# Order of the first layer's steps: experts a state ahead, VectorE's steps a state behind TensorE's

## The chip, the cores and the metric

One core of a Trainium2 chip. The metric is the device time of one execution in microseconds; the kernel before was timed three times (1878.56 us median, 1876.0 to 1883.16).

## The reference

Four layers, each `x = x + attn(norm(x)) * silu(ffn(norm(x)))`, on x of 4 sequences of 512 tokens, width 128. What matters here is layer 0 and its joint with layer 1:

```python
# layer 0, first half: a selective scan, inner width 256, 16 states
xz = x @ in_proj_w.T + in_proj_b              # x_part, z
x_conv = silu(causal depthwise conv(x_part))  # 4 taps
A = -exp(A_log); dt = softplus(x_conv @ dt_w.T + dt_b)
h = exp(dt*A)*h + dt*B_t*x_t                  # for each of the 16 states
y = sum over states of h*C_t, + D*x_conv
branch = (y * silu(z)) @ out_w.T + out_b
# layer 0, second half: 8 experts, width 512, top 2 of a gate, all computed
mixture = sum over e of weight_e * (gelu(x @ w1[e] + b1[e]) @ w2[e] + b2[e])
# layer 1: causal attention of 16 heads, layer norm, and 4 gated experts of width 704
```

## The kernel before, in words

All engines follow one list of steps, made on the host by `flow()`: `first_layer`, then `causal_alone`, `causal_beside_rope`, and so on. Each engine's block walks the list and does its part of each step, in that order, so the list sets the order on every engine; engines meet only at semaphores.

Layer 0 takes its four sequences b of 512 tokens one after the other. In a sequence there are 16 **states** s (steps `("s", 0, b, n)`, n = 16 b + s). For each:
- VectorE multiplies dt*x by the row B (L1946, two halves of 128x512), runs the scan of both halves (L1952) and multiplies by the row C (L1959);
- TensorE adds the first half's product into a PSUM bank by a matmul with the identity (`added`, L1086), a state later; GpSimd adds the second half (L2315);
- ScalarE makes exp(dt*A) for two states at a time (`da`, L1624).

Between the states TensorE and ScalarE work on the experts: 32 chunks of 128 hidden units for each sequence, two for each state. Step `f` of number k does on TensorE `expert_up(k)` (L1049, two matmuls of 128x512) and `expert_down(k-1)` (L1059, eight of 128x128), on ScalarE the Gelu (L1535, two). After four chunks an expert is whole: `sc` scales it on ScalarE (L1545, four pieces) and frees the PSUM bank, and `ac` adds it to the mixture on TensorE (L1120). The down matmul that begins the next expert waits for `sc`:

```python
if n and n % 4 == 0:
    pe.wait_ge(q[0, "y_free"], n // 4 + 1)
```

The head of the next sequence is spread over the states by the table `HEAD0_AT`: projections (`hx`), convolution (`cv`, L1073), `xv` (L2150 or L2147, as `zs`), the router (`gate`: TensorE L1007, VectorE's top two from L1801 on; `ge` an Exp on ScalarE; `cw` the weights), dt (`dt`, L1092), B and C rows (`br`), `mb0` (the weights turned on TensorE, L1115, and copied by VectorE, L1849), the softplus `hl` (ScalarE L1606 to L1608, Abs, Exp, Ln) and `ds` (VectorE L1936, L1937: dt and dt*x). The tail of the previous sequence is spread by `TAIL0_AT`: `yg` (y times silu(z), VectorE L2172, L2174), `op` (the out projection, TensorE L1106, and VectorE's sum of the bias, L1963), `cb` (the combination and moments), `nm` (norm) and `tr` (turned for the next layer). At s = 1 of a sequence TensorE starts the sum in the bank that `yg` has read (`skipped`, L1081), so it waits for `yg`.

ScalarE's functions lie in tables: Gelu in one, Exp and Tanh in one, Ln in one; the compiler puts a load (ACT_TABLE_LOAD) at every change. The two Gelus of each second state and the Exps of `da` alternate.

At the end of layer 0, `first_layer` puts in the first head items of layer 1 (`follow`: q, k, gate, weights, v), and `causal_alone` begins layer 1: score units `a` (VectorE's maxima L2096, L2088) woven with expert chunks `f` (TensorE L1014, L1017; ScalarE L1552; VectorE L1860, L1866).

## Time and profile before

| what | value |
|---|---|
| median of 3 runs | 1878.56 us |
| profiled execution: its own time, its span | 1880.91 us, 1879.1 us |
| TensorE busy, mean granted clock | 1542.9 us (82%), 0.867 |
| VectorE, ScalarE, GpSimd busy | 1148.0, 1059.4, 207.9 us |

The span is cut below into stages: before 48 us the head of sequence 0, to 162, 271, 380 and 473 the states of the four sequences, to 505 the joint with layer 1, and the rest (layers 1 to 3). A granted clock of 1.00 is 2.4 GHz, 0.50 is 1.2 GHz.

### The profile page before, as it was taken

To read this page: it belongs to the slowest core of one execution; us is meant where nothing else is said; L and a number is where in the kernel's file an instruction comes from. 1 tells how busy PE (TensorE), PEld (TensorE's weight loads), DVE (VectorE), ACT (ScalarE), POOL (GpSimd) and SP (SyncE) were. 2 spreads that over 40 slices of the span, in tenths; PEclk is the share of its full clock that TensorE was granted. 3 is DMA by queue.
4 is the path that set the end of the run, shared out by engine and by line. 5 is a ranking of instruction groups with operands and counts; after the bars stand their busy time and mean duration, and the time that the engine had idled before them with its cause. 6 is when DMAs were issued, how large, how long until landed. Compare 5 with 4: busy or idle time off the path is not lost. (4 is left out here: it accounts for less than half of the span.)

```text
span 1879.1 us, 24050 instructions
## 1 busy us (share of the span) xinstructions
PE 1542.9 (82%) x8656; PEld 778.9 (41%) x8656; DVE 1148.0 (61%) x2283; ACT 1059.4 (56%) x1786; POOL 207.9 (11%) x152
## 2 busy tenths in 40 slices
PE   5998989988699688977889778897577787878886
PEld 2555556555355344433434334343232242323442
DVE  4789989999764853456544665334535576665422
ACT  4787778866124146733566335665564435666585
POOL 1333342423000000000000000000000000001003
PEclk9899999999899799978998788987666777787898
DMA  5433232343301120113002030000350412021002
GB/s 167 123 72 76 74 85 68 88 140 101 107 19 51 45 58 18 50 36 96 25 1 63 23 101 19 18 1 16 107 124 10 138 57 80 12 79 30 24 2 73
DMA packets 91622, 116.30 MB, mean 62 GB/s; under 512 B 10096, under 2 KB 71536, under 8 KB 91120
## 3 DMA queue, kind: packets, MB, share of 16 engines
q1 hardware_dynamic: 89808, 110.05, 21.2%
q0 software_dynamic: 1696, 4.72, 0.9%
q8 instruction: 69, 1.13, 0.3%
q14 instruction: 49, 0.40, 0.1%
HBM read 83.27 MB, written 31.46 MB: 61 GB/s over the span
## 5 line engine op out<-in xcount | busy, mean ns | idle before, releaser
L1664 ACT ACTIVATE scratch<-ps 128x1024 f32<-128x1024 f32 x288 | 287.2, 1021 | 203.4 <-PE ps L1283 75.2
L2096 DVE TENSOR_REDUCE neg_max<-ps 128x2 f32<-128x1024 f32 (+2 forms) x224 | 234.9, 1068 | 131.5 <-PE ps L1233 130.0
L1653 ACT ACTIVATE ps<-ps 128x512 f32<-128x512 f32 x256 | 150.1, 586 | 98.1 <-PE ps L1279 97.6
L1313 PE MATMUL ps<-scratch,values 128*32 128x512 f32 (+3 forms) x1344 | 180.1, 624 | 16.2 <-ACT scratch L1664 10.1
L1952 DVE TENSOR_TENSOR_SCAN scratch<-scratch 128x512 f32<-128x512 f32 x128 | 159.5, 1285 | 3.6 <-ACT scratch L1624 3.5
L1860 DVE SCALAR_TENSOR_TENSOR gated<-tanh,ps 128x512 f32<-128x512 f32 x88 | 60.4, 686 | 137.3 <-ACT tanh L1552 137.1
L1552 ACT ACTIVATE tanh<-ps 128x512 f32<-128x512 f32 x88 | 52.3, 594 | 158.3 <-PE ps L1014 158.0
L1049 PE MATMUL ps<-xnt,weights_even 128*128 128x512 f32 x256 | 126.2, 615 | 7.4 <-ACT gated L1535 6.6
L2276 POOL TENSOR_SCALAR variance_eps<-mean_var 128x4 f32<-128x4 f32 x20 | 5.3, 264 | 1009.1 <-DVE mean_var L1780 1009.1
L1014 PE MATMUL ps<-xnt,weights_odd 128*128 128x512 f32 x176 | 109.4, 707 | 0.0
L1017 PE MATMUL ps<-xnt,weights_odd 128*128 128x512 f32 x176 | 98.0, 640 | 6.9 <-DVE values L2078 6.9
L2109 DVE COPY head_out<-ps 128x512 f32<-128x512 f32 x48 | 33.0, 687 | 109.6 <-PE ps L1313 109.6
L1036 PE MATMUL ps<-weights_odd,hidden 128*128 128x128 f32 x640 | 95.5, 294 | 0.0
L1233 PE MATMUL ps<-scratch 52*128 52x256 bf16 (+7 forms) x704 | 94.8, 338 | 0.0
L1036 PEld LDWEIGHTS ps<-weights_odd,hidden 128*128 128x128 f32 x640 | 81.9, 199 | 30.2 <-issue 28.3
L2315 POOL TENSOR_TENSOR weights_odd<-weights_odd,scratch 128x512 f32<-128x512 f32 x32 | 73.5, 2298 | 170.0 <-DVE scratch L1959 169.6
L1279 PE MATMUL ps<-scratch 48*128 48x512 bf16 x256 | 61.7, 454 | 36.5 <-ACT ps L1653 25.0
L2315 POOL TENSOR_TENSOR scratch<-scratch 128x512 f32<-128x512 f32 x32 | 67.8, 2120 | 131.8 <-DVE scratch L1959 131.7
L1049 PEld LDWEIGHTS ps<-xnt,weights_even 128*128 128x128 f32 x256 | 50.6, 199 | 74.3 <-issue 65.2
L1283 PE MATMUL ps<-scratch 48*128 48x512 bf16 x256 | 57.1, 448 | 29.6 <-DVE neg_max L2096 15.1
L1086 PE MATMUL ps<-scratch,consts 128*128 128x512 f32 x128 | 71.2, 639 | 12.2 <-DVE scratch L1959 12.2
L1959 DVE TENSOR_TENSOR scratch<-scratch 128x512 f32<-128x512 f32 x128 | 80.7, 669 | 0.0
(328 smaller groups left out, 2860.7 us busy)
## 6 DMA issues: line engine op xcount, KB each, us to landing
scratch<-state_rows SPq DMA_DIRECT2D x64, 512.0 KB, 4.8
scratch<-parts_scratch SPq DMA_DIRECT2D x288, 96.0 KB, 2.4
parts_scratch<-weights_even SPq DMA_DIRECT2D x168, 128.0 KB, 2.4
weights_odd<-in_l SPq DMA_DIRECT2D x8, 519.5 KB, 6.3
weights_even<-in_l SPq DMA_DIRECT2D x1, 4096.0 KB, 15.6
weights_odd<-in_l SPq DMA_DIRECT2D x1, 4096.0 KB, 13.6
parts_scratch<-gated SPq DMA_DIRECT2D x15, 128.0 KB, 2.4
slots_scratch<-head_out SPq DMA_DIRECT2D x5, 256.0 KB, 5.0
```

The source lines that it names most:

```text
L1014: pe.matmul(ps[:, UP, :], W(l, "w1")[:, P * f:P * (f + 1)], tokens(b), start=True, stop=True)\
L1017: pe.matmul(ps[:, MI, :], W(l, "w3")[:, P * f:P * (f + 1)], tokens(b), start=True, stop=True)\
L1036: mm = pe.matmul(ps[:, YB, P * j:P * (j + 1)], buf[lo:lo + n, P * j:P * (j + 1)], W(l, "w2")[lo:lo + n, P * src:P * (src + 1)], start=(one ...
L1049: pe.matmul(ps[:, up_bank(0, n), :], W(0, "w1")[:, P * f:P * (f + 1)], tokens(n // NF[0]), start=True, stop=True).then_inc(q[0, "up_ready" ...
L1233: mm = pe.matmul(place(col + c0, c1 - c0), lhs, stack_of(l, b, 1 + turn)[p0:p0 + KA[l], s, c0:c1], start=False, stop=True, skip_group_chec ...
L1313: mm = pe.matmul(ps[32 * i:32 * i + 32, PV, q0:q0 + n], (vx[b % 2] if l == 3 else vx[l - 1])[:, c, VW * h:VW * h + 32], grain(l, b, s)[:, ...
L1653: ins = act.activation(bank, bank, ACT.Exp, accum_out=dens[:, j, h:h + 1])
L1664: act.activation(dst, src, ACT.Exp).then_inc(q[l, "exp_done"], 1)
L1952: dve.tensor_tensor_scan(hs[:, g, :], da[n % RING][:, g, :], ub[:, g, :], 0.0, ALU.mult, ALU.add)\
L1959: tt(hc[n % 3][:, g, :], hs[:, g, :], bc_rows[n % RING][:, 1, :], ALU.mult).then_inc(q[0, "hc_ready"], 1)
L2096: ins = dve.tensor_reduce(dst, ps[:, base:base + 2, col:col + n], AX.X, ALU.max, negate=True)
L2315: pool.tensor_tensor(y1[b % 2], y1[b % 2], hc[n % 3][:, 1, :], ALU.add)\
```

## The change

The order of layer 0's steps, and the waits, banks and step names that go with it.
- `f` runs a state further ahead: two are done before the first state, and state n carries f(n+2) in place of f(n+1). `sc` goes from even to odd states, `ac` from odd to even ones; `da` stays at even ones, so it now stands between an expert's last Gelu and its `sc`.
- VectorE's part of the router becomes a step of its own, `gd`, a state after TensorE's `gate`, and `ge` follows one later; TensorE's `mb0` goes one state later, VectorE's copy is `mc`, a state after it; VectorE's bias sum is `ob`, a state after `op`.
- The last state is put behind the last experts' steps, VectorE's parts of layer 1's q and k (`qs`) between the tail's steps, and the last sequence's `nm` and `tr` behind layer 1's values and two first chunks.

```diff
@@ HEAD0_AT, TAIL0_AT, HEAD0_FIRST @@
-            6: (("xv", 0),), 7: (("gate", 0), ("zs", 0)), 8: (("ge", 0), ("dt", 0)), 9: (("dt", 1), ("cw", 0)),
-            10: (("br", 0), ("mb0", 0)), 12: (("hl", 0),), 13: (("ds", 0),)}
-TAIL0_AT = {0: ("yg",), 1: ("op",), 3: ("cb",), 5: ("nm",), 6: ("tr",)}
-HEAD0_FIRST = [("hx", c) for c in range(4)] + [("cv", 0), ("cv", 1), ("gate", 0), ("hz", 0), ("xv", 0), ("zs", 0),
+            6: (("xv", 0),), 7: (("gate", 0), ("zs", 0)), 8: (("gd", 0), ("dt", 0)), 9: (("ge", 0), ("dt", 1)),
+            10: (("cw", 0), ("br", 0)), 11: (("mb0", 0),), 12: (("mc", 0), ("hl", 0)), 13: (("ds", 0),)}
+TAIL0_AT = {0: ("yg",), 1: ("op",), 2: ("ob",), 3: ("cb",), 5: ("nm",), 6: ("tr",)}
+HEAD0_FIRST = [("hx", c) for c in range(4)] + [("cv", 0), ("cv", 1), ("gate", 0), ("gd", 0), ("hz", 0), ("f", 0), ("xv", 0), ("zs", 0),
@@ first_layer @@
-    out += [("da", 0, 0, 0), ("f", 0, 0, 0)]
+    out += [("da", 0, 0, 0), ("f", 0, 0, 1)]
...
+            if n == STATES - 1:
+                out += [("fl", 0, b, STATES), ("ac", 0, b, EXPERTS - 2), follow[0], ("sc", 0, b, EXPERTS - 1),
+                        ("ac", 0, b, EXPERTS - 1), follow[1]]
             out.append(("s", 0, b, n))
...
-            if s % 2 == 0 and n:
-                out.append(("sc", 0, (n // 2 - 1) // E0, n // 2 - 1))
-            out.append(("f" if n + 1 < STATES else "fl", 0, (n + 1) // NST, n + 1))
+            if s % 2 == 1 and n + 1 < STATES:
+                out.append(("sc", 0, (n // 2) // E0, n // 2))
+            if n + 2 < STATES:
+                out.append(("f", 0, (n + 2) // NST, n + 2))
...
-            elif s % 2 == 1 and n > 1 and (s != 3 or not b):
+            if s % 2 == 0 and n and (s != 2 or not b) and n + 2 < STATES:
                 out.append(("ac", 0, (n // 2 - 1) // E0, n // 2 - 1))
...
-    out += [follow[0], ("sc", 0, b, EXPERTS - 1), ("ac", 0, b, EXPERTS - 1), follow[1], ("tg", 0, b, 0), ("yg", 0, b, 0), ("op", 0, b, 0)]
-    out += follow[2:3] + [("cb", 0, b, 0)] + follow[3:4]
-    out += [("nm", 0, b, 0), ("tr", 0, b, 0)]
-    return out + follow[4:]
+    out += [("tg", 0, b, 0), ("qs", 1, 0, 0), ("yg", 0, b, 0), ("op", 0, b, 0), ("qs", 1, 0, 1)]
+    return out + [("ob", 0, b, 0), follow[2], ("cb", 0, b, 0)] + follow[3:]
@@ causal_alone @@
+    units = weave(a, chunks(0, 0, 7))
+    early = [item for item in units if item[0] == "f"][:2]
+    units = [item for item in units if item not in early]
+    out = early + [("nm", 0, NB - 1, 0)] + units[:4] + [("tr", 0, NB - 1, 0)] + units[4:] + [("mx", 1, 0, 0)] + chunks(0, 7, 9)
@@ up_bank @@
-            return (1, 2, UP)[f % 3] if l == 0 else UP
+            return (UP, 2, 1)[f % 3] if l == 0 else UP
@@ TensorE, "f" of layer 0 @@
                             pe.wait_ge(s_experts, 16)
+                            pe.wait_ge(q[0, "head_seen"], 3)
+                            pe.wait_ge(xnt_ready[before[l]], NB + 1)
+                        if n == 1:
                             pe.wait_ge(q[0, "head_seen"], HEAD0_USES)
-                            pe.wait_ge(xnt_ready[before[l]], NB + 1)
@@ VectorE: mc, ob, qs and gd do what mb0, op, q and gate did @@
-                    elif what == "mb0":
+                    elif what == "mc" or what == "mb0" and l:
                         mixture_weights(l, b)
...
+                    elif what == "ob":
                         branch0(b)
...
-                    elif what == "q":
+                    elif what == ("qs" if (l, b) == (1, 0) else "q"):
...
-                    elif what == "gate":
+                    elif what == ("gate" if l else "gd"):
                         gates(l, b, NPROJ[l] * (b + 1) - (l == 1))
```

How it moves the instructions, at three places (the line numbers of the changed kernel are 9 to 12 higher).

VectorE in sequence 0 around the router of sequence 1 (logits, top values), before and then now:

```order
L1959 TENSOR_TENSOR scratch<-scratch 128x512 x2
L1801 TENSOR_TENSOR logits<-ps,weights_even 128x4x8
L1808 MAX top_values<-logits 128x8 x4
L1812 MAX_INDEX top_index<-top_values,logits 128x8 x4
L1817 TENSOR_TENSOR gate_small<-top_values 128x4
L1819 CAST top_index_f<-top_index 128x32
L2147 SCALAR_TENSOR_TENSOR scratch<-weights_odd,scratch 128x1024
L1946 TENSOR_TENSOR scratch<-weights_odd,scratch 128x512 x2
L1952 SCALAR_TENSOR_TENSOR scratch<-scratch 128x512 x2
```

```order
L1970 TENSOR_TENSOR scratch<-scratch 128x512 x2
L2158 SCALAR_TENSOR_TENSOR scratch<-weights_odd,scratch 128x1024
L1957 TENSOR_TENSOR scratch<-weights_odd,scratch 128x512 x2
L1963 SCALAR_TENSOR_TENSOR scratch<-scratch 128x512 x2
L1970 TENSOR_TENSOR scratch<-scratch 128x512 x2
L1812 TENSOR_TENSOR logits<-ps,weights_even 128x4x8
L1819 MAX top_values<-logits 128x8 x4
L1823 MAX_INDEX top_index<-top_values,logits 128x8 x4
L1828 TENSOR_TENSOR gate_small<-top_values 128x4
L1830 CAST top_index_f<-top_index 128x32
```

The router's five rows stood right behind state 7 (with the head's `zs`, L2147); now state 8 comes first.

ScalarE in sequence 0 around the softplus (Abs, Exp, table, Ln: L1606 to L1608) of sequence 1, before and then now; `scratch` is exp(dt*A), `queries_keys` the scaled expert, `gated` and the other names Gelus:

```order
L1624 ACT_TABLE_LOAD
L1624 ACTIVATE scratch<-weights_odd,small_l 128x512 x4
L1606 ACTIVATE weights_odd<-scratch 128x1024
L1607 ACTIVATE weights_odd<-weights_odd 128x1024
L1608 ACT_TABLE_LOAD
L1608 ACTIVATE weights_odd<-weights_odd 128x1024
L1535 ACT_TABLE_LOAD
L1535 ACTIVATE gated<-ps,weights_even 128x512
L1535 ACTIVATE heads_out<-ps,weights_even 128x512
L1614 ACTIVATE scratch<-weights_odd,weights_even 128x512
L1545 ACTIVATE queries_keys<-ps,combine 128x128 x4
L1535 ACTIVATE values<-ps,weights_even 128x512 x2
```

```order
L1635 ACT_TABLE_LOAD
L1635 ACTIVATE scratch<-weights_odd,small_l 128x512 x4
L1617 ACTIVATE weights_odd<-scratch 128x1024
L1618 ACTIVATE weights_odd<-weights_odd 128x1024
L1619 ACT_TABLE_LOAD
L1619 ACTIVATE weights_odd<-weights_odd 128x1024
L1556 ACTIVATE queries_keys<-ps,combine 128x128 x4
L1546 ACT_TABLE_LOAD
L1546 ACTIVATE values<-ps,weights_even 128x512 x2
L1625 ACTIVATE scratch<-weights_odd,weights_even 128x512
L1546 ACTIVATE hidden<-ps,weights_even 128x512 x2
L1635 ACT_TABLE_LOAD
```

Before, a pair of Gelus came right behind the Ln and the scaled expert after them; now the scaled expert comes first, and the Gelus that stood there are ahead of the Exps (two rows above the first one shown).

VectorE at the end of layer 0 (`queries_keys` and `weights_even` are layer 1's q and k parts, `values` memsets), before and then now:

```order
L2058 CAST weights_even<-queries_keys 128x512
L2059 TENSOR_TENSOR queries_keys<-queries_keys,weights_even 128x512
L2060 CAST weights_even<-queries_keys 128x512
L2061 TENSOR_TENSOR weights_even<-queries_keys,weights_even 128x512
L2172 TENSOR_TENSOR scratch<-scratch 128x512
L2174 TENSOR_TENSOR scratch<-ps,scratch 128x512
L2163 MEMSET values 128x704
L2164 MEMSET values 128x704
L1963 TENSOR_TENSOR branch<-ps,weights_even 128x512
```

```order
L2184 TENSOR_TENSOR scratch<-scratch 128x512
L2186 TENSOR_TENSOR scratch<-ps,scratch 128x512
L2174 MEMSET values 128x704
L2175 MEMSET values 128x704
L2069 CAST weights_even<-queries_keys 128x512
L2070 TENSOR_TENSOR queries_keys<-queries_keys,weights_even 128x512
L2071 CAST weights_even<-queries_keys 128x512
L2072 TENSOR_TENSOR weights_even<-queries_keys,weights_even 128x512
L1974 TENSOR_TENSOR branch<-ps,weights_even 128x512
```

The memsets and the four rows of the second part now stand between the y times z rows (L2172, L2174) and the bias sum (L1963).

## Rows read from the trace of the kernel before

**Rows 1.** Busy time by stage: the states of sequence 1 and of sequence 3

```profile
core 0: us, PE busy (x) PEld busy (x) DVE busy (x) ACT busy (x) POOL busy (x), PEclk, DMA share, GB/s
162.00:271.00 109.00, 102.58 (x447) 62.76 (x446) 98.69 (x144) 84.10 (x133) 41.72 (x18) 0.97 0.32 77
...
380.00:473.00 93.00, 82.08 (x375) 51.11 (x374) 88.53 (x109) 60.86 (x100) 26.50 (x18) 0.96 0.41 119
```

**Rows 2.** VectorE's waits in the states' stretch, 48:473 (engine, line, releaser: total us, times, longest)

```profile
DVE branch L1963 <- PE ps L1106: 12.2, 3, 4.2
...
DVE logits L1801 <- PE ps L1007: 8.2, 3, 3.3
DVE scratch L1936 <- ACT weights_odd L1608: 4.4, 2, 2.2
DVE combine_t L1849 <- PE ps L1115: 4.1, 3, 1.5
DVE scratch L1952 <- ACT scratch L1624: 3.5, 2, 2.8
```

**Rows 3.** TensorE's timeline, sequence 1 (start, us, operation, [idle before <- releaser])

```profile
161.54 1.29 PE L1081 MATMUL ps<-weights_odd 128*128 128x512 f32 x2 [1.95 <-DVE scratch L2174]
162.62 1.91 PE L1086 MATMUL ps<-scratch,consts 128*128 128x512 f32 x2
164.32 2.58 PE L1049 MATMUL ps<-xnt,weights_even 128*128 128x512 f32 x4
...
172.03 1.02 PE L1086 MATMUL ps<-scratch,consts 128*128 128x512 f32 x2
172.89 1.88 PE L1049 MATMUL ps<-xnt,weights_even 128*128 128x512 f32 x4
...
176.39 1.02 PE L1065 MATMUL ps<-xnt,weights_even 128*128 128x512 f32 x2
...
219.22 1.12 PE L1086 MATMUL ps<-scratch,consts 128*128 128x512 f32 x2 [0.92 <-DVE scratch L1959]
...
252.01 1.13 PE L1049 MATMUL ps<-xnt,weights_even 128*128 128x512 f32 x2 [2.21 <-ACT gated L1535]
254.22 1.87 PE L1059 MATMUL ps<-weights_even,gated 128*128 128x128 f32 x8 [1.09 <-ACT queries_keys L1545]
...
257.63 1.23 PE L1086 MATMUL ps<-scratch,consts 128*128 128x512 f32 x2
...
270.91 1.43 PE L1081 MATMUL ps<-weights_odd 128*128 128x512 f32 x2 [2.11 <-DVE scratch L2174]
```

**Rows 4.** ScalarE's timeline at the softplus of sequence 2 (columns as in rows 3)

```profile
240.99 0.69 ACT L1535 ACTIVATE tanh<-ps,weights_even 128x512 f32<-128x512 f32 x1 [0.17 <-PE ps L1049]
241.69 1.28 ACT L1624 ACT_TABLE_LOAD   x1
242.99 2.56 ACT L1624 ACTIVATE scratch<-scratch,small_l 128x512 f32<-128x512 f32 x4
...
248.90 1.06 ACT L1608 ACTIVATE weights_odd<-weights_odd 128x1024 f32<-128x1024 f32 x1
...
253.03 1.14 ACT L1545 ACTIVATE queries_keys<-ps,combine 128x128 f32<-128x128 f32 x4
```

**Rows 5.** The line L1946 in 48:473: shortest, median and longest duration in ns

```profile
L1946 DVE TENSOR_TENSOR scratch<-scratch x64: 659/682/1758, 154.6 to 467.5; 128x512 f32<-128x512 f32 x64
```

**Rows 6.** TensorE's timeline before the first states

```profile
29.36 5.28 PE L1092 MATMUL ps<-weights_odd,weights_even 128*128 128x512 f32 x8 [3.16 <-DVE weights_odd L2150]
...
49.70 2.07 PE L1129 MATMUL ps<-weights_even,combine_t 8*128 8x128 f32 x8 [10.01 <-DVE combine_t L1849]
```

**Rows 7.** VectorE's timeline at the joint of the first two layers

```profile
483.42 0.69 DVE L1963 TENSOR_TENSOR branch<-ps,weights_even 128x512 f32<-128x512 f32 x1 [2.42 <-PE ps L1106]
...
497.94 0.88 DVE L2078 COPY values<-ps 128x128 f32<-128x128 f32 x4 [3.91 <-PE ps L1190]
...
501.18 0.69 DVE L1860 SCALAR_TENSOR_TENSOR gated<-tanh,ps 128x512 f32<-128x512 f32 x1 [1.23 <-ACT tanh L1552]
```

More of the change, by code:

```diff
@@ L400, in first_layer @@
             n = NST * b + s
+            if n == STATES - 1:
+                out += [("fl", 0, b, STATES), ("ac", 0, b, EXPERTS - 2), follow[0], ("sc", 0, b, EXPERTS - 1),
+                        ("ac", 0, b, EXPERTS - 1), follow[1]]
             out.append(("s", 0, b, n))
             if n == 0:
-                out += [("mb0", 0, 0, 0), ("mb1", 0, 0, 0)]
-            if s % 2 == 0 and n:
-                out.append(("sc", 0, (n // 2 - 1) // E0, n // 2 - 1))
-            out.append(("f" if n + 1 < STATES else "fl", 0, (n + 1) // NST, n + 1))
+                out.append(("mb0", 0, 0, 0))
+            if n == 1:
+                out.append(("mc", 0, 0, 0))
+            if n == 2:
+                out.append(("mb1", 0, 0, 0))
+            if s % 2 == 1 and n + 1 < STATES:
+                out.append(("sc", 0, (n // 2) // E0, n // 2))
+            if n + 2 < STATES:
+                out.append(("f", 0, (n + 2) // NST, n + 2))
             if s % 2 == 0 and n + 2 < STATES:
@@ L519, in causal_alone @@
     a = [("a", 1, 0, n) for n in range(20)]
-    out = weave(a, chunks(0, 0, 7)) + [("mx", 1, 0, 0)] + chunks(0, 7, 9)
+    units = weave(a, chunks(0, 0, 7))
+    early = [item for item in units if item[0] == "f"][:2]
+    units = [item for item in units if item not in early]
+    out = early + [("nm", 0, NB - 1, 0)] + units[:4] + [("tr", 0, NB - 1, 0)] + units[4:] + [("mx", 1, 0, 0)] + chunks(0, 7, 9)
     main, bc = [], None
@@ L1397, in attention @@
                             pe.wait_ge(s_experts, 16)
+                            pe.wait_ge(q[0, "head_seen"], 3)
+                            pe.wait_ge(xnt_ready[before[l]], NB + 1)
+                        if n == 1:
                             pe.wait_ge(q[0, "head_seen"], HEAD0_USES)
-                            pe.wait_ge(xnt_ready[before[l]], NB + 1)
                         expert_up(n)
```

## The prediction

> **What bounds the kernel now.** I read the busy times by stage first. In the states of sequence 1 TensorE is busy for 102.6 of 109 us at a granted clock of 0.97, VectorE for 98.7, ScalarE for 84.1 [rows 1]: two engines are nearly full, and the reader is to see that a wait taken from one is worth nothing where the other has no room. Sequence 3, which has no head of a next sequence to carry, is another case: VectorE 88.5 of 93, TensorE 82.1.
>
> Then the waits. VectorE loses 24.5 us to three lines: the branch sum L1963 (12.2), the router's logits L1801 (8.2) and the copied weights L1849 (4.1) [rows 2]. These are the waits that the change aims at. It loses another 2.2 at a softplus step (L1936; the row holds two) and 3.5 at the scans of states 2 and 4, waiting for ScalarE's Exps.
>
> Then TensorE's timeline in sequence 1 [rows 3]. From 161.54 to 252.01 it runs without a gap but for 0.92 us. So VectorE's waits at the branch, the router and the copy stand in a stretch that TensorE sets; they are the slack of the engine that isn't the bound. TensorE itself loses time at two places in a sequence: at the softplus (2.21 and 1.09 idle, then 257.63 - 254.22 = 3.41 us for work of 1.78 at full clock, so 1.6 lost at the lower clock), and at `yg` (2.11 idle in this sequence and 1.95 in the one before, then 2.78 for 1.72 and 2.58 for 1.88, so 1.8 lost the same way).
>
> **The prices.** From one dense state [rows 3]: a sum or any fp32 matmul of 512 columns takes 172.89 - 172.03 = 0.86, the two up matmuls 1.72, and up and down together 176.39 - 172.89 = 3.50, so down 1.78. ScalarE [rows 4]: Gelu 0.7, table load 1.3, the four Exps 2.5, from the landing of the second up matmul (240.99) to the end of the Ln (249.96) 9.0, and the scaled expert 1.1.
>
> **The change part by part.**
>
> *The three VectorE steps a state later.* Their 24.5 us of waits go, or nearly. In sequences 0 to 2 I count the VectorE side at nothing, since TensorE covers it. What it does give there is TensorE's small wait for a product after the router (0.92 [rows 3]): VectorE no longer holds state 8 behind the logits. In sequence 3 VectorE is the bound [rows 1], so its branch wait of about 4.0 is on the path. The GpSimd add that ran inside that wait then falls on VectorE: L1946 takes 659 ns at best and 1758 where an add overlaps it [rows 5], so 1.1 comes back. **-3.0**, between -4.1 and 0.
>
> *Experts a state ahead, `sc` on odd states: the softplus.* This is the part that can cost. At state 12 ScalarE's list was load, Exps, softplus, load, Gelus, scaled expert. Now the Gelus stand ahead of the Exps, and the scaled expert comes right behind the Ln. Count from the landing of the second up matmul of state 12. ScalarE ends the Ln at 9.0 and the scaled expert at 10.1. TensorE has down (1.8), `ac` (2.6), the sum (3.5), up (5.2), and its next down begins an expert, so it waits to 10.1: **4.9 idle** where it was 3.3. With the same lost 1.6 it is at 13.5. Then sum and up 16.1, down and `ac` 18.7, sum and up 21.3; the next scaled expert is ready at 16.1 + 0.7 + 1.3 + 2.5 + 1.1 = 21.7, so 0.4 idle; down 23.5, sum and up 26.1, down and `ac` 28.8, the first projection of the next head 29.7. The y product reaches it, before and after, by the same chain (Ln, `ds`, two and a half states), 270.91 - 240.99 = 29.9 after that landing. So TensorE comes to `yg` as it is ready: the idle 2.1 there has moved to the softplus. For a clock that stays low longer after 4.9 than after 3.3 I add 0.4 in each of three: **+1.2**, between 0 and +10.2 (3.4 more each, twice the slow piece).
>
> *From `yg` to the next softplus, sequences 1 and 2.* With no wait at `yg` the clock doesn't fall there: -1.8. The 0.92 goes: -0.9. One `ac` has moved ahead of `yg`: -0.9. Against it, `sc` now stands behind the Exps. In state 3: ScalarE 0.7 + 1.3 + 2.5, a projection's evacuation (the size of a Gelu) 0.7 and 1.1, so 6.3; TensorE down, projection, sum, up, 5.2: 1.1 idle. In state 5, where the convolution's evacuations and the Tanh stand ahead of it, I take the same, in state 7 0.4: +2.6. The sum is -1.0 in each, **-2.0**, between -7.2 (no such waits) and +5.2 (each of the two longer waits followed by the 1.8 of slow clock).
>
> *Sequence 0.* The first up matmuls fill the idle 3.16 before the dt projections, which took 5.28 for four matmuls of 0.86 [rows 6]: 1.8 was slow clock. Against it the router's Exp now follows a Gelu, a load of 1.3 on the way to the first state. VectorE's 3.5 of waits for Exps go, as the first Gelus are done before. The idle 10.01 before 49.70 shrinks by one up and down; but a further state's experts then stand ahead of the convolution that VectorE waits for. I take **-1.5**, between -4.0 and +1.3.
>
> *The added table loads.* In layer 0's list there are 8 more, two for each router's Exp, 8 x 1.3 = 10.3 us of ScalarE. It has 25 idle of 109 in a sequence [rows 1], and at that place it waits for TensorE's dt anyway: nothing, at worst 1.3 in three sequences. In the trace the first Exp starts 1.30 after its load starts [rows 4]. The Trainium skill (ScalarE: Activation LUTs, What ACT_TABLE_LOAD costs) has a drain beside the load and some 2.66 us for every switch. By that the 8 would be 21.3 us, and every scaled expert behind a load 1.4 later; the row shows the load alone, so I go by 1.3.
>
> *The joint.* Putting the second q and k part and the memsets between `yg` and the branch sum covers the projection: its 2.42 goes. With two chunks started before the norm, VectorE has their products to do and the values are in time: 3.91 and 1.23 [rows 7]. All three are on VectorE's path, 7.5. But the two chunks form a chain of their own (up, Tanh, product, next up) at a TensorE that comes from idleness; I leave 2.5 for it: **-5.0**, between -7.5 and -1.0. SyncE's q and k parts leave 2.7 later, and the scores that need them now come after the chunks: nothing.
>
> The sum is -3.0 + 1.2 - 2.0 - 1.5 - 5.0 = -10.3, against the profiled execution 1880.9 - 10.3 = 1870.6. The median of the runs shown is 2.35 lower than that execution, so 1878.6 - 10.3 = **1868.3**.
>
> **The rivals.**
>
> *VectorE's waits were on the path.* For it: it is 90% busy, and all sequences would speed up by what the three lines show. Against it: TensorE's gapless 90 us. It gives 24.5 less the adds that fall back on nine waits, 9 x 1.1 = 9.9, so -14.6, with the joint -5 and the start -2: 1857. Without the adds it would be 1847. The Trainium skill (SBUF — State Buffer, SBUF: two separate sides) has it that VectorE with two SBUF inputs and GpSimd take the port pair in turns for a whole instruction, and speaks for the first; rows 5 agree.
>
> *Nothing but the ends.* The waits for `sc` eat all that the sequences gain, and the chunk chain most of the joint's: -3, so 1875.5. For it: every one of these waits is worked out, not seen.
>
> *Slower: ScalarE's order holds TensorE.* Mechanism: `sc` behind Exps and softplus, and the clock behind it. If each wait of some 1.1 is followed by 1.8 at the lower clock, twice a sequence, three times (+10.8), and the slow piece after 4.9 idle is twice as long (+10.2), less the other gains of 11.5: +9.5, 1888. It decides from the point where TensorE comes to `yg` some 3 us after VectorE. Against it: after 0.92 idle the clock held [rows 3].
>
> **How the numbers follow.** About 0.5% (9.4 us) is what a measurement of this kernel can tell from no change. Forecast 0.44, first rival 0.20, second 0.24, third 0.12. Of the forecast's 0.44, 0.27 is over the 9.4 and 0.17 within. Faster 0.27 + 0.20 + 0.03 = 0.50; same 0.17 + 0.21 = 0.38; slower 0.12. The range reaches from a little past the first rival to between the second and the third: 1853 to 1884.
>
> **What would show it.** Right: VectorE's waits on L1963, L1801 and L1849 gone but sequences 1 and 2 still 106 to 109 us long; TensorE idle of about 5 before a down matmul behind each softplus, released by the scaled expert, and none over 0.5 at the first y sum; sequence 3 3 us shorter; VectorE at the joint without the waits of 2.4 and 3.9. Wrong: sequences 1 and 2 under 104 (first rival), or TensorE's clock below 0.95 there with waits for `queries_keys` in states 3 and 5 (third).

## The result, and the profile after

The changed kernel takes **1869.2 us** (median of 15 runs, 1863.9 to 1874.0), the kernel before 1878.3 on the same chips: ratio **0.9952**, 95% interval 0.9943 to 0.9962, so 9.1 us less. The forecast was 1868.3. The profiled execution has a span of 1867.5 us (1879.1 before), TensorE busy 1532.7 (1542.9), ScalarE 1067.8 (1059.4), VectorE 1150.3 (1148.0), a granted clock of 0.873 (0.867).

VectorE's waits in the states' stretch, answering to rows 2 (engine, line, releaser: total us, times, longest; lines 1947, 1963 and 2161 are 1936, 1952 and 2150 of before):

```profile
DVE weights_odd L2161 <- ACT weights_odd L1599: 19.1, 3, 9.3
DVE scratch L1947 <- ACT weights_odd L1619: 10.5, 2, 5.5
DVE weights_odd L1947 <- ACT weights_odd L1619: 4.8, 1, 4.8
DVE scratch L1963 <- ACT scratch L1635: 1.6, 1, 1.6
```

The three waits that the change aims at, 24.5 us, are gone. VectorE's waits for ScalarE have grown in their place, from 19.0 us in the kernel before (8.9 of it at the convolution) to these 36.0, at the convolution (L2161) and at the softplus (L1947) above all. TensorE's timeline, answering to rows 3, first the y sum of sequence 0 (L1090), then sequence 1:

```profile
160.22 1.02 PE L1090 MATMUL ps<-weights_odd 128*128 128x512 f32 x2
...
177.07 2.05 PE L1068 MATMUL ps<-weights_even,hidden 128*128 128x128 f32 x16 [1.03 <-ACT queries_keys L1556]
...
249.01 2.08 PE L1068 MATMUL ps<-weights_even,gated 128*128 128x128 f32 x8 [4.87 <-ACT queries_keys L1556]
250.88 1.92 PE L1068 MATMUL ps<-weights_even,heads_out 128*128 128x128 f32 x8
252.59 1.59 PE L1095 MATMUL ps<-scratch,consts 128*128 128x512 f32 x2
...
261.56 2.05 PE L1068 MATMUL ps<-weights_even,hidden 128*128 128x128 f32 x16 [0.44 <-ACT queries_keys L1556]
```

This is the walk of the prediction: 4.87 idle behind the softplus, no wait at the y sum, 1.03 in state 3, and (not shown) 0.76 in state 5 and 0.50 in state 7. Every wait has the scaled expert as its releaser.

The start of a state's scans is a clock that is at hand in every kernel here. From this point on I give lengths between them: "sequence 1" is from the scans of state 16 to those of state 32, and so on; "the joint" is from those of state 63 to the copy of the first negated maxima (535.86 before, 528.13 after, both rows below).

```profile
535.86 0.68 DVE L2104 CAST xnt_sequence<-ps 16x512 bf16<-16x512 f32 x1 [1.19 <-PE ps L1241]
```

```profile
528.13 0.68 DVE L2115 CAST xnt_sequence<-ps 16x512 bf16<-16x512 f32 x1 [1.20 <-PE ps L1250]
```

| us | before | after | difference |
|---|---|---|---|
| to state 16 | 156.68 | 153.21 | -3.5 |
| sequence 1 | 109.4 | 109.75 | +0.4 |
| sequence 2 | 108.7 | 108.9 | +0.2 |
| sequence 3 (15 states) | 94.45 | 91.2 | -3.3 |
| the joint | 66.65 | 65.05 | -1.6 |
| sum | 535.86 | 528.13 | -7.7 |

So 7.7 us are in place at the first negated maxima. Behind them the code and its order are the same. From these maxima to the last copy of negated maxima of layer 3 the two traces take 1256.0 and 1252.9 us, and those of all kernels here lie between 1242.4 and 1257.1: what a median has beyond the trace of layer 0 and the joint can be of this kind. Layer 0 has a smaller uncertainty of the same sort: the kernels before, of run 2 and of run 6 have one list up to state 16 and come there at 156.7, 158.7 and 157.5. At the joint VectorE's two aimed waits (2.42 and 3.91, rows 7) are gone too, but TensorE, then VectorE, have new ones. TensorE's timeline there, then VectorE's:

```profile
484.27 2.08 PE L1026 MATMUL ps<-xnt,weights_odd 128*128 128x512 f32 x2 [5.19 <-DVE values L2089]
486.14 1.91 PE L1023 MATMUL ps<-xnt,weights_odd 128*128 128x512 f32 x2
...
493.03 0.39 PE L1225 MATMUL ps<-consts 128*128 128x128 bf16 x2 [2.37 <-DVE neg_max L2107]
```

```profile
486.45 0.69 DVE L1877 SCALAR_TENSOR_TENSOR hidden<-gated,ps 128x512 f32<-128x512 f32 x1 [1.64 <-issue]
488.72 0.69 DVE L1871 SCALAR_TENSOR_TENSOR gated<-tanh,ps 128x512 f32<-128x512 f32 x1 [1.59 <-ACT tanh L1563]
...
499.13 1.22 DVE L2099 TENSOR_REDUCE neg_max<-ps 128x4 f32<-128x1024 f32 x1 [2.43 <-PE ps L1242]
```

The reader is to see the two early chunks as a chain: a pair of matmuls of 512 columns takes 1.9 to 2.1 at the lower clock instead of 1.0 (L1023 at 478.06 was 1.02), and VectorE waits between them. Its wait of 1.59 is for the Tanh; that of 1.64 has no releaser in the profile, but the product behind it starts at 486.45, as the pair L1026 ends (484.27 + 2.08 = 486.35). Then the maxima come bunched and wait for the scores.

### The profile page after: what moved, and what is told of

Its sections match the earlier page's. It is cut to its first block and busy times, and to the rows that moved or that the text cites. A ratio compares the mean times of both kernels' runs of the same rounds, so it can differ in the third digit from the quotient of the medians.

```text
span 1867.5 us, 24058 instructions
## 1 busy us (share of the span) xinstructions
PE 1532.7 (82%) x8656; PEld 772.5 (41%) x8656; DVE 1150.3 (62%) x2283; ACT 1067.8 (57%) x1794; POOL 208.6 (11%) x152
## 3 DMA queue, kind: packets, MB, share of 16 engines
q8 instruction: 69, 1.13, 0.2%
## 5 line engine op out<-in xcount | busy, mean ns | idle before, releaser
L1664 ACT ACTIVATE ps<-ps 128x512 f32<-128x512 f32 x256 | 150.1, 587 | 97.2 <-PE ps L1288 96.8
L1963 DVE TENSOR_TENSOR_SCAN scratch<-scratch 128x512 f32<-128x512 f32 x128 | 163.9, 1320 | 1.6 <-ACT scratch L1635 1.6
L1058 PE MATMUL ps<-xnt,weights_even 128*128 128x512 f32 x256 | 121.8, 598 | 8.7 <-ACT hidden_shared L1546 8.0
L1023 PE MATMUL ps<-xnt,weights_odd 128*128 128x512 f32 x176 | 111.5, 719 | 0.0
L1026 PE MATMUL ps<-xnt,weights_odd 128*128 128x512 f32 x176 | 99.8, 651 | 12.0 <-DVE values L2089 12.0
L2327 POOL TENSOR_TENSOR weights_odd<-weights_odd,scratch 128x512 f32<-128x512 f32 x32 | 80.4, 2514 | 159.6 <-DVE scratch L1970 159.3
L2327 POOL TENSOR_TENSOR scratch<-scratch 128x512 f32<-128x512 f32 x32 | 61.6, 1924 | 135.0 <-DVE scratch L1970 135.0
```

What stands on the lines that cost most here:

```text
L1023: pe.matmul(ps[:, UP, :], W(l, "w1")[:, P * f:P * (f + 1)], tokens(b), start=True, stop=True)\
L1026: pe.matmul(ps[:, MI, :], W(l, "w3")[:, P * f:P * (f + 1)], tokens(b), start=True, stop=True)\
L1058: pe.matmul(ps[:, up_bank(0, n), :], W(0, "w1")[:, P * f:P * (f + 1)], tokens(n // NF[0]), start=True, stop=True).then_inc(q[0, "up_ready" ...
L1664: ins = act.activation(bank, bank, ACT.Exp, accum_out=dens[:, j, h:h + 1])
L1963: dve.tensor_tensor_scan(hs[:, g, :], da[n % RING][:, g, :], ub[:, g, :], 0.0, ALU.mult, ALU.add)\
L2327: pool.tensor_tensor(y1[b % 2], y1[b % 2], hc[n % 3][:, 1, :], ALU.add)\
```

## The experiments

I took the change as three parts: **VectorE's steps** (gate, router's Exp, mixture weights and branch sum a state later), the **experts ahead** (up matmuls, Gelus and scaled experts), and the **joint**. The theory after the first reading was that of the prediction, TensorE sets sequences 0 to 2, so VectorE's steps give nothing there; the rival was that they give what the waits suggest. All were timed against the kernel before.

**1. Without the joint.** The change with the end of `first_layer` and `causal_alone` put back:

```diff
-    out += [("tg", 0, b, 0), ("qs", 1, 0, 0), ("yg", 0, b, 0), ("op", 0, b, 0), ("qs", 1, 0, 1)]
-    return out + [("ob", 0, b, 0), follow[2], ("cb", 0, b, 0)] + follow[3:]
+    out += [("qs", 1, 0, 0), ("qs", 1, 0, 1), ("tg", 0, b, 0), ("yg", 0, b, 0), ("op", 0, b, 0)]
+    return out + [("ob", 0, b, 0), follow[2], ("cb", 0, b, 0), follow[3], ("nm", 0, b, 0), ("tr", 0, b, 0)] + follow[4:]
...
+    out = weave(a, chunks(0, 0, 7)) + [("mx", 1, 0, 0)] + chunks(0, 7, 9)
```

> The change without its end of layer 0: the two q and k parts, the last norm with its transposes, and the order of the first causal scores and chunks stand as before. Theory (the joint gives little, since its two early chunks run at TensorE's lower clock and later units wait): -7.5 from the kernel before, ratio 0.9960. Rival (the joint gives the 5 us of the prediction and layer 0 only 4): ratio 0.9978. A trace whose rows up to the last state are those of the change, and then the waits of 2.4 at the branch sum and 3.9 at the values back.

Measured 1876.7 us, ratio 0.9987 (0.9970 to 1.0004). By the trace it is 4.6 us ahead at state 63 and its joint takes 67.8. The median lies above both expectations, though the rival's 0.9978 is in the interval; the trace (4.6 + a joint 1.1 longer) is against the theory's 7.5. Run 12 comes back to what the times have beside the trace.

**2. The joint alone.** The same lines the other way round, in the kernel before.

> The kernel before with the end of layer 0 alone changed. Theory: -1.6, ratio 0.9991, within the noise. Rival: -5, ratio 0.9973. If both parts of the change are independent, this and the run without the joint add up to the whole (0.9952).

Measured 1876.4, 0.9986 (0.9967 to 1.0004); its joint takes 65.4, 1.25 less than before. The theory's size, though the base is loose: kernels with the joint's order as before take 66.65 (before), 66.7 (run 6), 67.1 (run 5) and 67.95 (run 3).

**3. VectorE's steps alone.** The kernel before with

```diff
-             6: (("xv", 0),), 7: (("gate", 0), ("zs", 0)), 8: (("ge", 0), ("dt", 0)), 9: (("dt", 1), ("cw", 0)),
-             10: (("br", 0), ("mb0", 0)), 12: (("hl", 0),), 13: (("ds", 0),)}
- TAIL0_AT = {0: ("yg",), 1: ("op",), 3: ("cb",), 5: ("nm",), 6: ("tr",)}
+             6: (("xv", 0),), 7: (("gate", 0), ("zs", 0)), 8: (("gd", 0), ("dt", 0)), 9: (("ge", 0), ("dt", 1)),
+             10: (("cw", 0), ("br", 0)), 11: (("mb0", 0),), 12: (("mc", 0), ("hl", 0)), 13: (("ds", 0),)}
+ TAIL0_AT = {0: ("yg",), 1: ("op",), 2: ("ob",), 3: ("cb",), 5: ("nm",), 6: ("tr",)}
```

In sequence 0 the copy of the weights moves to state 1 and `mb1` to state 2 with it (not shown).

> The kernel before with VectorE's steps a state later alone (gate and Exp, mixture weights, branch sum); experts and joint as before. Theory (TensorE sets sequences 0 to 2): sequences 1 and 2 stay within 1 us, sequence 3 is 3 shorter, -4 in all, ratio 0.9979. Rival (VectorE's waits were on the path): -12 to -15, ratio 0.993.

Measured **1866.7, 0.9932** (0.9908 to 0.9956): the theory falls. Sequences 1 and 2 take 105.5 and 105.2, 3.9 and 3.5 less than before, and state 63 comes 15.35 us earlier, next to the 14.6 of the first rival's sum.

**4. The experts ahead alone.** The kernel before with the states' loop of the change, `head_seen` and the bank rotation with it:

```diff
-            if s % 2 == 0 and n:
-                out.append(("sc", 0, (n // 2 - 1) // E0, n // 2 - 1))
-            out.append(("f" if n + 1 < STATES else "fl", 0, (n + 1) // NST, n + 1))
+            if s % 2 == 1 and n + 1 < STATES:
+                out.append(("sc", 0, (n // 2) // E0, n // 2))
+            if n + 2 < STATES:
+                out.append(("f", 0, (n + 2) // NST, n + 2))
```

> The kernel before with the experts a state ahead alone; VectorE's steps and the joint as before. Theory: the wait at the first y sum moves to the softplus (4.9 idle there, none at the y sum), sequence 0 gives 3 to 4, sequences 1 and 2 within 1 us, ratio 0.9980 to 0.9990. Rival (VectorE's waits decide, and the experts make them longer, since the convolution and the logits stand behind one more state's experts): sequences 1 and 2 longer by 1 to 3 us each, ratio 1.000 or above.

Measured 1881.4, 1.0008 (0.9989 to 1.0027). Sequence 1 is 1.6 longer, sequence 2 0.3, state 63 1.7 later: the rival, as to direction. Beside VectorE's steps the same part costs far more: without the joint, state 63 stands at 453.86 with VectorE's steps alone and at 464.59 with both, 10.7 later.

So the blind sum was right by luck: two errors cancel. VectorE's steps give 15, not 3; the experts ahead take 10 back. The next runs ask how.

**5 and 6. VectorE's steps cut in two.** In 5 `TAIL0_AT` stays as before, in 6 only it is changed (`2: ("ob",)`).

> The kernel before with the gate, the router's Exp and the mixture weights a state later; the branch sum stays where it was, as do experts and joint. Theory (of VectorE's waits for TensorE in a sequence only the last before the softplus, logits and copied weights, sets when TensorE meets the softplus and the y product; the branch wait before them is absorbed by them): nearly all that VectorE's steps gave in sequences 0 to 2 is here, 4 per sequence, about -12 by the last state less the 3 of sequence 3, so -9 by the last state and 0.995 to 0.996 in the times. Rival (each wait taken away counts by its own length): the branch's 12.2 of the 24.5 stay, so half: -6 to -7 by the last state.

> The kernel before with the branch sum one state later and nothing else. Theory: sequences 1 and 2 unchanged within 0.5 (the logits' waits grow by what the branch wait loses, 4 each), sequence 3 is 3 shorter: -3 by the last state, ratio 0.998 to 0.999. Rival (each wait counts by its length): -8 or more.

| us | before | 3: both | 5: gate, weights | 6: branch sum | 4: experts ahead | 1: 3 and 4 | 8: scaled first | 
|---|---|---|---|---|---|---|---|
| to state 16 | 156.7 | 152.1 | 153.0 | 157.5 | 158.1 | 154.45 | 153.9 |
| sequence 1 | 109.4 | 105.5 | 105.5 | 109.4 | 111.0 | 109.9 | 107.8 |
| sequence 2 | 108.7 | 105.2 | 105.2 | 108.9 | 109.0 | 109.05 | 107.45 |
| sequence 3 | 94.45 | 91.05 | 92.8 | 91.0 | 92.9 | 91.15 | 91.15 |
| median | 1878.3 | 1866.7 | 1865.0 | 1876.2 | 1881.4 | 1876.7 | 1863.9 |
| ratio | | 0.9932 | 0.9933 | 0.9983 | 1.0008 | 0.9987 | 0.9920 |

In sequences 1 and 2 both are as the theory had it. By the last state run 5 gives 12.7 and not 9, and its ratio lies below the 0.995 to 0.996 of the theory; run 6 gives 2.5 where 3 was expected. The branch wait, the longest of rows 2, is worth nothing in sequences 1 and 2 (in 6 the logits' wait of sequence 1 grows from 2.0 to 3.7) and 3.4 in sequence 3; the gate and the weights alone make sequences 1 and 2 as short as both together. Here the waits pass their length on: of those ahead of the place where VectorE's lateness costs something, only the last counted.

Half of the 3.4 is not the branch step's own. Run 5 has the list of the kernel before in sequence 3 and takes 92.8, and so does run 2, where 94.45 stands for the kernel before. VectorE's branch sum in sequence 3, before, then in run 2:

```profile
388.60 0.69 DVE L1963 TENSOR_TENSOR branch<-ps,weights_even 128x512 f32<-128x512 f32 x1 [4.01 <-PE ps L1106]
```

```profile
388.92 0.69 DVE L1964 TENSOR_TENSOR branch<-ps,weights_even 128x512 f32<-128x512 f32 x1 [2.31 <-PE ps L1107]
```

In the trace of the kernel before the clock fell behind the y sum of this sequence (2.77 idle, then 1.49 and 2.78 for the sum and the up matmuls), in that of run 2 it held (2.65 idle, then 0.86 and 1.72), and the projection that VectorE waits for came 1.7 sooner. Against such kernels the branch step is worth 1.8.

What VectorE's steps give in sequence 1 can be read in two stretches. TensorE's timeline of 3, to be read against rows 3 (L1083, L1088, L1051 and L1061 are L1081, L1086, L1049 and L1059 there):

```profile
156.99 1.10 PE L1083 MATMUL ps<-weights_odd 128*128 128x512 f32 x2 [1.94 <-DVE scratch L2177]
157.93 1.02 PE L1088 MATMUL ps<-scratch,consts 128*128 128x512 f32 x2
158.79 1.88 PE L1051 MATMUL ps<-xnt,weights_even 128*128 128x512 f32 x4
...
244.68 1.99 PE L1051 MATMUL ps<-xnt,weights_even 128*128 128x512 f32 x2 [2.33 <-ACT gated L1537]
246.90 1.77 PE L1061 MATMUL ps<-weights_even,gated 128*128 128x128 f32 x8 [0.23 <-ACT queries_keys L1547]
...
262.50 1.10 PE L1083 MATMUL ps<-weights_odd 128*128 128x512 f32 x2 [2.11 <-DVE scratch L2177]
```

The first stretch runs from the y sum to the landing of the last up matmul before the softplus (where ScalarE's second Gelu starts): 161.54 to 240.99 before, 156.99 to 233.66 here, 79.45 and 76.67, 2.8 less. TensorE sets it, as I read. 0.92 of the 2.8 is the wait after the router. 1.0 can be read between the first two operations (164.32 - 161.54 = 2.78, here 158.79 - 156.99 = 1.80); the up matmuls behind them take 2.42 and 1.71 (to 166.74 and 160.50), so 0.7 more. These 1.7 are the slow clock behind the y sum, and it went although the wait of 1.94 ahead of it stays.

The second stretch, from that landing to the next y sum, takes 29.92 before and 28.84 here, 1.1 less. TensorE doesn't set it: it waits for the y product in both. Its second wait at the softplus, 0.23 where it was 1.09, is no gain either: the up matmuls ahead of it ran at the lower clock and took 1.99 where they had taken 1.13, and 1.13 + 1.09 is 1.99 + 0.23. The scaled expert lets TensorE on 13.2 us after the landing in both (254.22 and 246.90). The chain is that of the prediction, the Ln, then VectorE's dt and dt*x (`ds`) and the states. VectorE's `ds` and the multiplication behind it, with GpSimd's adds, before:

```profile
249.99 1.35 DVE L1936 SCALAR_TENSOR_TENSOR weights_odd<-weights_odd 128x1024 f32<-128x1024 f32 x1 [2.21 <-ACT weights_odd L1608]
251.37 2.17 DVE L1937 TENSOR_TENSOR weights_odd<-weights_odd 128x1024 f32<-128x1024 f32 x1
253.47 1.28 DVE L1946 TENSOR_TENSOR scratch<-scratch 128x512 f32<-128x512 f32 x2
238.65 13.82 POOL L2315 TENSOR_TENSOR scratch<-scratch 128x512 f32<-128x512 f32 x3 [5.18 <-DVE scratch L1959]
```

and in 3:

```profile
242.66 1.22 DVE L1938 SCALAR_TENSOR_TENSOR weights_odd<-weights_odd 128x1024 f32<-128x1024 f32 x1 [3.85 <-ACT weights_odd L1610]
243.92 1.22 DVE L1939 TENSOR_TENSOR weights_odd<-weights_odd 128x1024 f32<-128x1024 f32 x1
245.06 1.28 DVE L1948 TENSOR_TENSOR scratch<-scratch 128x512 f32<-128x512 f32 x2
233.72 7.58 POOL L2318 TENSOR_TENSOR scratch<-scratch 128x512 f32<-128x512 f32 x2 [2.41 <-DVE scratch L1961]
```

Both `ds` start 9.00 after the landing, and from the multiplication behind them to the y sum it is 17.44 in both. In between are 3.48 us before and 2.40 here: before, GpSimd's adds run until 252.47, beside dt*x; in 3 VectorE has given its products earlier and they have ended at 241.30. The dt*x is long in the kernel before and in runs 2, 4 and 6, and short in every kernel whose router steps stand a state later. Together 3.9. Of this I had counted the 0.92 in the prediction; what I did not see is that the slow clock would go without the wait, and that VectorE's lateness costs 1.1 beside GpSimd's adds.

The same two stretches show what the experts ahead cost. In the change they take 78.74 (160.22 to 238.96) and 30.57 (to 269.53), 2.1 and 1.7 more than in 3. The first is the waits for the scaled expert in states 3, 5 and 7 (1.03, 0.76 and 0.50). In the second TensorE, behind its wait of 4.87 and the slow matmuls after it, comes to the y sum later than the y product.

**7. VectorE's steps and the joint**, without the experts ahead: the version that the above points to.

> The whole change except the experts a state ahead: VectorE's steps a state later, and the new joint. Theory (the experts ahead cost 10, the joint gives 2 to 7): 2 to 5 below the kernel with VectorE's steps alone, so 1861 to 1865, ratio 0.991 to 0.9925. Rival (the joint needs the experts ahead, since its early chunks then find an empty queue): no better than VectorE's steps alone, 0.993.

Measured **1853.6, 0.9859** (0.9837 to 0.9881), better than either expectation; 12 takes the same kernel once more. Its states are those of 3 (105.5 and 105.2), its joint takes 65.6 instead of 67.95.

**8. The scaled expert first.** The change with `sc` moved behind the Gelus of its last chunk, ahead of Exps and softplus:

```diff
-            if s % 2 == 1 and n + 1 < STATES:
-                out.append(("sc", 0, (n // 2) // E0, n // 2))
             if n + 2 < STATES:
                 out.append(("f", 0, (n + 2) // NST, n + 2))
+                if s % 2 == 0:
+                    out.append(("sc", 0, (n // 2) // E0, n // 2))
```

> The whole change with one move more: the scaled expert right behind the Gelus of its last chunk, ahead of the Exps and the softplus, instead of behind them. Theory (the experts ahead cost time through TensorE's waits for the scaled expert: 4.9 at each softplus, 1.0, 0.8 and 0.5 at others, and the clock behind them): these waits go, 7.6 idle per sequence becomes some 4 at the softplus and the y sum, sequences 1 and 2 are 3 to 4 shorter each, -9 to -12 against the change, 1858 to 1861. Rival (the chain from the softplus to the y product sets the length, whatever TensorE waits for in it): the wait goes back to the y sum, sequences within 1 us of the change, 1868.

Measured 1863.9, 0.9920 (0.9904 to 0.9936), above the theory's 1858 to 1861. Sequence 1 is 2.0 shorter than in the change, half of what the theory had. TensorE's waits of sequence 1, for 160:270 (engine, line, releaser: total, times, longest), in the change and here:

```profile
PE ps L1068 <- ACT queries_keys L1556: 7.6, 5, 4.9
```

```profile
PE ps L1058 <- ACT values L1546: 4.6, 1, 4.6
PE ps L1090 <- DVE scratch L2186: 0.6, 1, 0.6
PE ps L1074 <- ACT weights_odd L1588: 0.5, 1, 0.5
```

The wait for `sc` is gone, and one of 4.6 for a Gelu has taken its place: 7.6 idle became 5.7, and 1.9 is what the sequence lost. Without the experts ahead it is 2.3, 0.7 and 0.6 (run 7), 3.6, and 2.3 shorter again. The stretch from the y sum to the landing before the softplus is that of run 3 again (158.74 to 235.44, 76.70). The other one is 31.08 where run 3 has 28.84, 2.2 more: the scaled expert (1.14) and ScalarE's wait of 1.10 for its down matmul now stand between that landing and the Exps, so the Ln and everything behind it come later. The half that is left is thus again ScalarE's list, and in this stretch it is the rival's chain, from the softplus to the y product, that sets the length.

**9. The softplus in two pieces**, in the kernel of 7: Abs and Exp in state 10, the Ln in state 12.

```diff
-            10: (("cw", 0), ("br", 0)), 11: (("mb0", 0),), 12: (("mc", 0), ("hl", 0)), 13: (("ds", 0),)}
+            10: (("cw", 0), ("br", 0), ("ha", 0)), 11: (("mb0", 0),), 12: (("mc", 0), ("hl", 0)), 13: (("ds", 0),)}
...
-            def softplus(b):
+            def softplus_begun(b):
...
                 own.link(act.activation(tmp[:, :, :], tmp[:, :, :], ACT.Exp, scale=-1.0))
+
+            def softplus(b):
                 act.activation(tmp[:, :, :], tmp[:, :, :], ACT.Ln, bias=1.0).then_inc(q[0, "dt_ln"], 1)
```

> The change without the experts ahead (the run vector_and_joint), and with the softplus in two pieces: Abs and Exp in state 10, behind its four Exps, the table load and the Ln in state 12. Theory (what is left of TensorE's idle time per sequence, some 2.3 at the softplus and 0.6 behind it with the lower clock after them, comes from ScalarE's list being one long piece there): the wait shrinks to under 1, sequences 1 and 2 are 2 to 3 shorter each (103 us), the last state 6 to 8 earlier, 1846 to 1849. Rival (the piece put into state 10 makes the same wait there, since its Gelus come 2.1 later): sequences within 1 us, 1853.

Measured 1854.3, 0.9875 (0.9847 to 0.9902): no better than 7 and 12 in the times. TensorE's timeline of sequence 1:

```profile
155.92 1.10 PE L1086 MATMUL ps<-weights_odd 128*128 128x512 f32 x2 [1.95 <-DVE scratch L2184]
156.85 1.76 PE L1091 MATMUL ps<-scratch,consts 128*128 128x512 f32 x2
158.41 2.88 PE L1054 MATMUL ps<-xnt,weights_even 128*128 128x512 f32 x4
...
243.50 1.12 PE L1054 MATMUL ps<-xnt,weights_even 128*128 128x512 f32 x2 [0.41 <-ACT gated L1540]
245.72 1.16 PE L1064 MATMUL ps<-weights_even,gated 128*128 128x128 f32 x8 [1.10 <-ACT queries_keys L1550]
...
261.38 1.10 PE L1086 MATMUL ps<-weights_odd 128*128 128x512 f32 x2 [2.12 <-DVE scratch L2184]
```

The wait at the softplus is 0.41 and 1.10 where 7 has 2.34 and 0.56. The theory holds in sequence 2, which takes 103.4, if not quite by its 2 to 3. Sequence 1 takes 105.5 as in 7, but it begins with the slow clock, which fell behind the y sum's wait of 1.95: the sum and the up matmuls took 1.56 and 2.71 instead of 0.86 and 1.72. From its softplus on it has the gain: 26.90 from the landing to the y sum (234.48 to 261.38) where run 3 has 28.84. State 63 comes 4.1 us earlier than in 7, not 6 to 8, and 2.2 of that stands at state 16 already; by the negated maxima of layer 3 (1766.09 in this trace, 1766.59 in that of 7) 0.5 is left of it.

**10 and 11. The joint cut in two**, on VectorE's steps. 10 has the q and k parts and the memsets between the y product and the branch sum (`qs`), 11 the early chunks and the late norm.

> VectorE's steps a state later with one half of the new joint: the q and k parts and the memsets between the y product and the branch sum; last norm and causal units as before. Theory (the halves add up, this one covers the projection's 2.4): 1 to 2 of the joint's 2.3 in the trace, by the first negated maxima. Rival: it only moves the parts, 0, since the norm then waits the same.

> VectorE's steps a state later with the other half of the new joint: two chunks of layer 1 ahead of the last norm, the norm's transposes among the causal scores; q and k parts as before. Theory: 1 or less in the trace by the first negated maxima, since the two chunks run at the lower clock while TensorE has little else, and the transposes stand between scores later. Rival (the 3.9 of the wait for the values is gained): 3 to 4.

10: 1864.3, 0.9917 (0.9895 to 0.9939), joint 64.9; 11: 1862.4, 0.9918 (0.9895 to 0.9941), joint 68.9; against 67.95 for VectorE's steps alone and 65.6 with both halves. By the joint's length the first half gives 3.0, more than the theory, and the second costs 0.9 (0.7 by run 7 against 10): below the theory, and against the rival's 3 to 4. The 3.0 is more than VectorE's wait for the projection; it is the projection that comes earlier and is faster. TensorE's branch projection (L1108) in 3, then in 10:

```profile
464.32 3.75 PE L1108 MATMUL ps<-weights_even,scratch 128*128 128x128 f32 x16 [3.94 <-DVE scratch L2177]
```

```profile
464.31 2.02 PE L1108 MATMUL ps<-weights_even,scratch 128*128 128x128 f32 x16 [1.68 <-DVE scratch L2177]
```

Counted from the scans of state 63 it starts at 10.5 and at 8.2, since one q and k part less stands ahead of the y product on VectorE (TensorE waits 1.68 and not 3.94), and its sixteen matmuls run at full clock. (In the change the projection starts as early, 8.1 after those scans, but takes 3.76: there the clock did not hold.) Of these 4.0 one comes back behind it. The second half does remove the values' wait of 3.9 on VectorE and puts the chain of chunks at the lower clock in its place.

**12. VectorE's steps and the joint once more**, the kernel of 7 beside 9 to 11.

> The change without the experts ahead once more, beside the others on one chip. Theory (the trace explains 14 to 15 us by the first negated maxima; what the times had beyond it, 10 us in layers 1 to 3, whose code is the same, was chance of the granted clock): 1858 to 1864, ratio 0.989 to 0.992. Rival (something in layers 1 to 3 does follow from the joint): again 1852 to 1856, ratio 0.985 to 0.988.

Measured 1856.1, **0.9883** (0.9863 to 0.9902): at the edge of the rival's values by the median, the theory's within the interval. The trace explains 15.9 us by the first negated maxima (520.01 against 535.86), the times give 22 to 23. What is beyond is in layers 1 to 3, whose code and order are the same in all of these kernels: from the first to the last negated maxima 1256.0 before, 1246.0 and 1245.9 in 7 and 12. There I compared 7 and 3, TensorE by windows of 10 us from the same matmul of layer 3 on (busy, instructions, granted clock, DMA share, GB/s). Run 7:

```profile
1614.20:1624.20 10.00, 8.40 (x59) 0.83 0.03 9
1624.20:1634.20 10.00, 7.12 (x34) 0.72 0.34 96
1634.20:1644.20 10.00, 7.95 (x63) 0.94 0.44 121
1644.20:1654.20 10.00, 7.64 (x72) 1.00 0.33 100
```

Run 3, the same windows:

```profile
1619.60:1629.60 10.00, 8.37 (x59) 0.83 0.03 9
1629.60:1639.60 10.00, 7.29 (x46) 0.83 0.34 95
1639.60:1649.60 10.00, 6.87 (x43) 0.73 0.52 144
1649.60:1659.60 10.00, 7.80 (x56) 0.75 0.19 56
```

For sixty microseconds the two are alike; then the clock is granted at other moments, and the stretch between two copies of negated maxima takes 97.2 us in 7 and 100.6 in 3. In the traces this stretch is 97.2, 97.9, 100.6 or 101.3 us, the one before it 107.4 or 110.6 to 110.7, and each kernel has some mixture (run 12 has 107.3 and 100.6, the change 110.7 and 97.95). What picks among them was not found; that it hangs on the phase with which a kernel arrives would explain why it stays through the runs of one kernel, and was not tried.

## Why the prediction came out, point by point

- **Total**: 1868.3 against 1869.2, and this is luck: the terms for VectorE's steps and for the experts ahead were wrong by 12 and 13 us and nearly cancel. By the trace of layer 0 and the joint it is -7.7 against the -10.3 of the sum, and the rest of the measured 9.1 comes in layers that the change does not touch.
- *"In sequences 0 to 2 I count the VectorE side at nothing, since TensorE covers it"*: **this step failed.** Run 3 measured -3.9 and -3.5 in sequences 1 and 2 and -4.55 to state 16. The waits of rows 2 did lie in TensorE's shadow, but VectorE came out of them late, and that cost 0.92 at TensorE's wait after the router, which I had priced under another heading, and 1.1 at dt*x, which ran beside GpSimd's adds. The other 1.7 are the slow clock behind the y sum: it was gone in run 3 with the wait still there.
- *"-1.0 each"* for `yg` to the softplus, and *+1.2* at the softplus, for the experts ahead: **failed as a price.** The walk was right in its waits (4.9, 1.1, 1.1, 0.4, 0.4 forecast; 4.87, 1.03, 0.76, 0.50, 0.44 measured). But it was set against the kernel before and credited with -0.9 for the wait after the router and -1.8 for the clock, both of which VectorE's steps give alone. Against these steps the experts ahead cost 4.4 and 3.9 in sequences 1 and 2 (runs 1 and 3). *"So TensorE comes to `yg` as it is ready"*, 29.9 after the landing, missed too: the y product is ready 28.8 after it once dt*x is short, and TensorE comes at 30.6.
- With the softplus' +0.4, sequences 1 and 2 were forecast at -0.6 each; they measured +0.4 and +0.2, the difference of two terms of nearly 4.
- *Sequence 0, -1.5 + 0.4*: mis-sized, -3.5 measured. Run 3 has -4.55 there: state 9 comes 5.1 us earlier once VectorE no longer stands at the logits (state 8 7.65, but in part because the router's own rows now follow it). Single traces of one list differ by 2 us at this place.
- *Sequence 3, -3.0*: -3.3 measured; run 6 alone gives 3.4. The reason given holds, but the size needed a trace with the slow clock behind that y sum: against runs 2 and 5, where it held, the step is worth 1.8.
- *The joint, -5.0*: mis-sized, -1.6 measured. I left 2.5 for the chain of the two chunks; it took all that the values' wait gave and 0.7 to 0.9 more (runs 7 and 11). The gain of the other half was not the wait of 2.42 as such: the projection starts 2.3 earlier, and in runs 7, 10 and 12 it runs at full clock as well, which it does not in the change.
- *The added table loads, nothing*: in line with sequences 1 and 2 of run 5, which has the same loads and is 3.9 shorter. ScalarE's timeline of the change at the softplus:

```profile
245.58 1.28 ACT L1619 ACT_TABLE_LOAD   x1
246.88 1.06 ACT L1619 ACTIVATE weights_odd<-weights_odd 128x1024 f32<-128x1024 f32 x1
```

The Ln starts 1.30 after its load, and the wait behind this chain came out at 4.87 where 1.3 a load gave 4.9. The Trainium skill (ScalarE: Activation LUTs, What ACT_TABLE_LOAD costs) gives some 2.66 us for a switch, 1.38 of it a drain. By an estimate from that page the wait, with two loads on its chain, would be 2.8 longer, 7.6; the trace does not agree, and the measurement decides.

- *First rival, 1857*: its price came out for VectorE's steps (-14.6 forecast, -15.35 by the trace, -11.7 in the times), its mechanism did not: run 6 takes the largest of the waits away and sequences 1 and 2 don't move. The price was met by luck as well.
- *Third rival*, ScalarE's order holds TensorE: this is what the experts ahead do, by its waits. Its slow clock behind each short wait did not come: behind the 1.03 the sixteen down matmuls took 2.05, about full clock. The total did not rise because VectorE's steps paid for the waits.

What isn't settled: why the clock falls behind the y sum in one kernel and holds in another, which is 1.7 of the 3.9 of sequence 1, and the 6 to 11 us beyond the trace's account in runs 7 and 12.

## What to carry to other kernels

A wait on the engine that is not the bound is worth what its lateness costs later, and in this kernel only the last of a chain of such waits counted: follow the waiting engine forward to the next place where the full engine idles for it, or where its own work on the path meets another engine's (here dt*x and GpSimd's adds). A wait that shrinks is not yet a gain: look whether the instructions ahead of it only ran slower. A change of several parts that are each argued to be near zero should be run part by part: here one part gave 15 us and another took 10 back, and the kernel without the second (1853.6 and 1856.1 us in two sets of runs, 0.9859 and 0.9883) beats both the kernel before and the change; by the traces 7.5 us of its lead over the change are made by the first negated maxima, and the rest is in untouched layers. Running work ahead on an engine whose list has one long piece put, here, more in front of that piece or behind it, and one of the two chains through it came later each time (runs 1 and 8).
